# Eight-core macaron block on Trainium2: the low part of the probabilities of key tile 7 on GpSimd instead of VectorE

## The chip, the cores and the metric

The kernel runs on all 8 cores of one Trainium2 chip (trn2). Each core computes its own share and there is no exchange between cores. The metric is the device time of one execution in microseconds (us), which is that of the slowest core. Engines are named as in the profile: PE (TensorE matmul), PEld (TensorE weight load), DVE (VectorE), ACT (ScalarE), POOL (GpSimd), SP (SyncE).

## The reference, cut to what matters

A "macaron" block on x of shape (4, 1024, 256): half a feed-forward layer, attention, half a feed-forward layer. The attention has 16 heads with a latent of 64, and this is the part that the change touches:

```python
x = x + 0.5 * ffn(layernorm(x))
# attention, per head h:
scores = einsum('bqhd,bkhd->bhqk', query, key) * scale
probs  = softmax(scores, axis=-1)
ctx    = einsum('bhqk,bkhd->bqhd', probs, v)
x = x + einsum('bsc,oc->bso', ctx, out_w)
x = x + 0.5 * ffn(layernorm(x))
```

## The kernel before, in words

Two cores share one of the four batches; each owns 512 queries and builds the keys of all 1024 tokens. Float32 products are made with split operands: a tensor is rounded to a high part (`fp32r`), and the low part is the tensor minus the high part; a product then takes three matmuls. The probabilities are split too: `prob` is the exponential (f32), `p_hi` its rounded copy, and the low part `prob - p_hi` is stored as float16, in `even_lows` or `odd_lows` by the parity of the group.

The attention loop goes over NG = 16 groups n (0 to 15). A group is 256 queries of 2 heads, 512 columns. For each of the KT = 8 key tiles kt (128 keys) of a group:

- PE: `scores` (L1568), three matmuls of 512 columns into one half of `s_pair`.
- ACT: `exps` (L1067) writes `prob`, a ring of four buffers, so that the exponential of a key tile waits until the low part of the tile four before it is done; `round_off` (L1079) writes `p_hi`, one tile behind the exponential.
- the low part (`low_probabilities`, L833): `by_vector(n, kt)` says which engine makes it. Before the change DVE makes key tiles 3 and 7 (`DVE_LOWS`) and POOL the other six. In the last two groups (`late(n)`, n = 14 and 15) DVE makes both parts of tiles 1, 3, 5, 7 (`LATE_DVE`).
- PE: `context` (L1585), the high products, two key tiles at a time, LAG_P = 2 pairs behind the scores, so that the last two pairs of group n-1 are computed in group n.

Behind the last pair of a group PE runs `context_low` (L1597): eight float16 matmuls with all eight low parts. It waits for both semaphores that count low parts, `at.plo_g` (POOL) and `at.plo_v` (DVE). After it stand, in PE's order, a transpose of the maxima (L1554) and `project` (L1495), the queries of group n+3. The waits are written out by hand:

```python
def context_low(n):
    pe.wait_ge(at.plo_g, pool_lows(n, KT - 1))
    pe.wait_ge(at.plo_v, vector_lows(n, KT - 1))
```

Everything is written by hand, one program for each engine, each in a fixed order. DVE's order in group n (1 to 13) is: row maxima of group n+2, block 0 (`maxima`, `mx`, L1313, from PSUM); the low part (n-1, 7) (L833); `context_out` (`cT_lo`, L1367, one operand in PSUM); maxima block 1; `maxima_out` (`rotated`, L1340); `rotate` (`q_sb` and twice `rotated`, L1243, from PSUM); maxima block 2; the low part (n, 3); `normalise` (`ctx_tok`, L1356, L1359, L1361); maxima block 3; `low_queries` (`q_lo`, L839). PE's maxima matmuls (`pre_bank`, L1518) reuse one double bank, so each block waits for DVE's reduction of the block before.

POOL's order in group n is: low parts 0, 1, 2, then `rotate` (L927, an addition into `q_sb` that waits for DVE's `rotate`), then low parts 4, 5, 6; in group 11 two small instructions of a normalisation (L440, L442) stand ahead of them. In group 0 one split of output weights (L550) stands between. DVE also computes the statistics (L429, L434, group 10) and the normalised rows (L449, group 11) for the second feed-forward layer.

ACT's `context_copy` (`o_sb`, L1085) waits for `context_low`, and ACT's `latent_queries` (`q_sb`, L1024) for PE's `project`; DVE's `rotate` waits for that.

Of the kernel before, what the change touches and what calls it, by code (L numbers as in the profile page):

```python
# [56 lines left out]

NORMS = [0, 2, 4, 6] + [0, 2, 6, 4] + [0, 2]
KEYS, LAST = 4, 8
DVE_LOWS = (3, 7)  # L60
LATE_DVE = (1, 3, 5, 7)
SECOND_NORM = PAIRS + 2
PROB_BUFS, SPLIT_BUFS = 4, 8
# [13 lines left out]
def reach(eng, semaphore, value):  # L77
    if value > 0:
        eng.wait_ge(semaphore, value)
# [15 lines left out]
def late(n):  # L95
    return n >= NG - LEAD_M


def by_vector(n, kt):
    return kt in (LATE_DVE if late(n) else DVE_LOWS)  # L100

# [24 lines left out]
def pairs_through(n, kt):  # L126
    return (KT // 2) * n + kt // 2 + 1
# [150 lines left out]
def macaron(nc, x_in, gu_in, dn_in, scales_in, rows_in, kvd_in, qn_in, qp_in, kvu_in, ow_in, rope_in, qrope_in, out):  # L278
    x_dram = x_in.rearrange("(t p) d -> p t d", p=P)
    out_dram = out.rearrange("(t p) d -> p t d", p=P)  # L280
    with ExitStack() as top:
# [144 lines left out]
        def norm_stats(dve, m):  # L426
            s = m % 2
            for t in range(HT):
                ins = nc.vector.bn_stats(bn[:, s, t, :], x[:, NORMS[m] + t, :])  # L429
            ins.then_inc(ln.stats, 1)  # L430
            dve.wait_ge(ln.stats, m + 1)
            nc.vector.memset(step[:, :], 0.0)
            for t in range(HT):
                ins = nc.vector.bn_aggr(mv[:, s, t, :], bn[:, s, t, :])  # L434
            ins.then_inc(ln.aggr, 1)
# [391 lines left out]
        def low_probabilities(eng, vec, done, n, kt):  # L827
            if late(n) and by_vector(n, kt):
                eng.wait_ge(at.phi_v, vector_highs(n, kt))
            else:  # L830
                eng.wait_ge(at.phi, scalar_highs(n, kt))
            reach(eng, at.pv_lo, n - 1)
            vec.tensor_tensor(p_lo[n % 2][:, kt, :], prob[:, kt % PROB_BUFS, :],  # L833
                              f32(p_hi[:, kt % SPLIT_BUFS, :]), ALU.subtract).then_inc(done, 1)

        def low_queries(eng, vec, n):

            eng.wait_ge(at.qhi, n + 1)
            vec.tensor_tensor(q_lo[n % Q_BUFS][:, :, :], q_sb[:, :, :], f32(q_hi[n % Q_BUFS][:, :, :]), ALU.subtract  # L839
                              ).then_inc(at.qlo, 1)  # L840
# [9 lines left out]
        with nc.Block() as block:  # L850
# [310 lines left out]
            def _(dve):  # L1161
# [69 lines left out]
                def rotate(n):  # L1231

                    dve.wait_ge(at.qp, n + 1)
                    dve.wait_ge(at.qlat, n + 1)
                    dve.wait_ge(ld.qcs, 16 * (n // PAIRS + 1))
                    reach(dve, at.qhi, n)
                    reach(dve, at.qtok, n)
                    middle = LAT + HALF
                    for out, to, here, table in ((q_sb, slice(LAT, P), slice(LAT, P), 0),
                                                 (rotated, slice(LAT, middle), slice(middle, P), 1),  # L1240
                                                 (rotated, slice(middle, P), slice(LAT, middle), 1)):
                        rows_ = here.stop - here.start
                        ins = nc.vector.tensor_tensor(out[to, :, :], query_bank(n)[here, :].rearrange("p (h q) -> p h q", h=2),  # L1243
                                                      qcs[here, table, :].unsqueeze(1).to_broadcast([rows_, 2, HC]), ALU.mult)
                    ins.then_inc(at.rope, 1)
# [63 lines left out]
                def maxima(n, b):  # L1309
                    dve.wait_ge(at.pre, HG * (n - 1) + b + 1)  # L1310
                    if b == 0 and n >= 2:
                        dve.wait_ge(at.mT, n - 1)
                    nc.vector.reduce_max(mx[n % 2][:, b:b + 1], maxima_bank(n, b), AX).then_inc(at.mx, 1)  # L1313
# [24 lines left out]
                def maxima_out(n):  # L1338
                    dve.wait_ge(at.shhi, n + 1)
                    nc.vector.scalar_tensor_tensor(sh_lo, C_BANK[0:HG, 0:P], -1.0, f32(sh_hi),  # L1340
                                                   ALU.mult, ALU.subtract).then_inc(at.shlo, 1)

                def probabilities(n, kt):
                    if late(n):
                        dve.wait_ge(at.e, KT * n + kt + 1)
                        reach(dve, at.pv, pairs_through(n, kt - SPLIT_BUFS))
                        nc.vector.tensor_copy(p_hi[:, kt % SPLIT_BUFS, :], prob[:, kt % PROB_BUFS, :]
                                              ).then_inc(at.phi_v, 1)
                    low_probabilities(dve, nc.vector, at.plo_v, n, kt)

                def normalise(n):

                    dve.wait_ge(at.oT, n + 1)
                    reach(dve, at.cT, n - 1)
                    o_sum = ctx_tok[n % 2]
                    nc.vector.reduce_sum(o_sum[:, :, :], C_BANK.rearrange("q (b e l) -> q b l e", b=HG, e=2), AX  # L1356
                                         ).then_inc(at.sum, 1)
                    dve.wait_ge(at.sum, n + 1)
                    nc.vector.reciprocal(rec[:, :], o_sum[:, :, ONE]).then_inc(at.rec, 1)  # L1359
                    dve.wait_ge(at.rec, n + 1)  # L1360
                    nc.vector.tensor_tensor(o_sum[:, :, :], o_sum[:, :, :],  # L1361
                                            rec[:, :].unsqueeze(2).to_broadcast([P, HG, LAT]), ALU.mult
                                            ).then_inc(at.ctx, 1)

                def context_out(n):
                    dve.wait_ge(at.cT_hi, n + 1)
                    nc.vector.tensor_tensor(cT_lo[n % 2][:, :], C_BANK[:, 0:HC], f32(cT_hi[n % 2][:, :]), ALU.subtract  # L1367
                                            ).then_inc(at.cT_lo, 1)

                def residual(e):  # L1370
                    dve.wait_ge(at.op, PAIRS * (e + 1))
                    xs = x[:, HT * e:HT * (e + 1), :]
                    nc.vector.tensor_tensor(xs, Y_BANK.rearrange("p (t d) -> p t d", d=HID), xs, ALU.add
                                            ).then_inc(at.xres, 1)
# [30 lines left out]
                for n in range(NG):  # L1405
                    if n == 0:

                        maxima(1, 2)
                        maxima(1, 3)
                        maxima(2, 0)  # L1410
                        maxima(2, 1)
                        maxima_out(1)
                        rotate(LEAD_Q)
                        maxima(2, 2)
                        probabilities(0, 3)
                        maxima(2, 3)
                        low_queries(dve, nc.vector, LEAD_Q)
                        continue
                    ahead = n + LEAD_M < NG
                    if ahead:  # L1420
                        maxima(n + LEAD_M, 0)
                    probabilities(n - 1, 7)
                    if n >= 2:
                        context_out(n - 2)
                    if ahead:
                        maxima(n + LEAD_M, 1)
                    if by_vector(n, 1):
                        probabilities(n, 1)
                    if n + 1 < NG:
                        maxima_out(n + 1)  # L1430
                    if n + LEAD_Q < NG:
                        rotate(n + LEAD_Q)
                    if ahead:
                        maxima(n + LEAD_M, 2)
                    probabilities(n, 3)
                    normalise(n - 1)
                    if by_vector(n, 5):
                        probabilities(n, 5)
                    if ahead:
                        maxima(n + LEAD_M, 3)  # L1440
                    if n + LEAD_Q < NG:
                        low_queries(dve, nc.vector, n + LEAD_Q)
                    if n == PAIRS + 1:
                        residual(0)
                    if n == SECOND_NORM:
                        dve.wait_ge(at.xres, 1)
                        nc.vector.memset(step[:, :], 0.0)
                        norm_stats(dve, LAST)
                    if n == SECOND_NORM + 1:
                        norm_apply(dve, LAST)  # L1450
                    if n == SECOND_NORM + 3:
                        norm_low(dve, LAST)
# [377 lines left out]
```

## Time and profile before

| what | us |
|---|---|
| median of 3 runs | 356.64 (356.02 to 359.05) |
| the profiled execution | 356.61 |
| span of its slowest core (core 1), first to last instruction | 354.7 |
| around the span | 1.9 |
| spans of the eight cores | 348.8 to 354.7 |

The profile is one execution, read on core 1. The attention loop runs from about 105 us to 326 us in it; before it come the loads, the first feed-forward layer and the keys, behind it the second feed-forward layer. A timeline row gives the start and the duration of an instruction, and in brackets how long its engine was idle before it and what ended that. PE matmuls are pipelined: the next one starts before the shown end of the one before, so that starts are compared and not ends.

### The profile page before, as it was taken

The page shows a single profiled execution, that of the slowest core. Times are in us where ns is not written, and L with a number is a line of the kernel's source. Part 1 is how long each engine was busy: PE and PEld are TensorE (multiplying, and loading weights), DVE is VectorE, ACT ScalarE, POOL GpSimd, SP SyncE. Part 2 cuts the span into 40 slices and gives each one's busy share as a digit, 9 for nine tenths or more (in the row PEclk, how much of TensorE's full clock was granted, in tenths as well). Part 3 has the DMA queues.
Part 4 walks back from the last instruction along what each step waited for, and adds up shares of the span by engine and source line. Part 5 has one row for each costly group of instructions (what it writes and reads, how often), then busy time and mean ns, then how long its engine had stood idle before and what let it go on. Part 6 is the DMA issues. An engine that isn't in the chain of part 4 may idle for free.

```text
span 354.7 us, 5649 instructions; the slowest of 8 cores (348.8 to 354.7 us)
## 1 busy us (share of the span) xinstructions
PE 326.9 (92%) x1860; PEld 260.4 (73%) x1860; DVE 269.4 (76%) x439; ACT 231.8 (65%) x423; POOL 212.3 (60%) x192
## 2 busy tenths in 40 slices
PE   5879796999879999999999999999999899999997
PEld 5857785888637676776776777867767577778986
DVE  3398779468896877978879779779788797885632
ACT  2636432252448988878879788788788688876432
POOL 3326416466637967858659668677596486543513
PEclk9699899899989999999999999999999999999999
DMA  6999100000000000000000000000000000000000
GB/s 111 310 316 339 66 2 0 12 5 1 3 0 2 0 0 3 0 0 2 15 2 2 0 2 1 1 2 0 0 2 2 2 0 0 2 1 2 0 31 31
DMA packets 5340, 11.30 MB, mean 32 GB/s; under 512 B 640, under 2 KB 4288, under 8 KB 4672
## 3 DMA queue, kind: packets, MB, share of 16 engines
q1 hardware_dynamic: 4608, 10.36, 9.1%
q10 hardware_dynamic: 704, 0.60, 1.2%
q8 instruction: 15, 0.25, 0.3%
q14 instruction: 13, 0.11, 0.1%
HBM read 10.36 MB, written 0.52 MB: 31 GB/s over the span
## 4 chain that ended last, share of the span: by engine, by line
PE 49%; DVE 30%; issue 6%; POOL 5%; ACT 4%; DMA 4%; SPq 1%; DVEq 0%; POOLq 0%; ACTq 0%
DVE mx L1313 9%; PE s_pair L1568 8%; PE pair L1495 6%; DVE rotated L1243 5%; PE pre_bank L1518 5%; PE pair L1597 4%; PE pair L1585 4%; DMA kvu<-in_kvu 4%; PE pair L579 3%; PE bank L595 3%; DVE q_sb L1243 3%; POOL odd_lows L833 2%; PE pre_bank L579 2%; PE pre_bank L668 2%; DVE xn L449 2%
## 5 line engine op out<-in xcount | busy, mean ns | idle before, releaser
L1067 ACT ACTIVATE prob<-s_pair,raise_p 128x512 f32<-128x512 f32 x128 | 88.0, 689 | 30.4 <-PE s_pair L1568 22.6
L1313 DVE TENSOR_REDUCE mx<-pre_bank 128x1 f32<-128x1024 f32 x58 | 70.6, 1217 | 6.7 <-PE pre_bank L1518 6.2
L1079 ACT ACTIVATE p_hi<-prob 128x512 fp32r<-128x512 f32 x120 | 75.5, 629 | 0.0
L833 POOL TENSOR_TENSOR odd_lows<-prob,p_hi 128x512 f16<-128x512 f32 x46 | 66.8, 1467 | 14.5 <-ACT p_hi L1079 13.5
L833 POOL TENSOR_TENSOR even_lows<-prob,p_hi 128x512 f16<-128x512 f32 x46 | 66.0, 1447 | 13.3 <-ACT p_hi L1079 11.4
L1568 PE MATMUL s_pair<-q_hi,kst_lo 128*128 128x512 f32 x128 | 51.9, 406 | 0.5 <-issue 0.3
L1568 PE MATMUL s_pair<-q_hi,kst_hi 128*128 128x512 f32 x128 | 50.1, 392 | 0.0
L1568 PE MATMUL s_pair<-q_lo,kst_hi 128*128 128x512 f32 x128 | 50.1, 392 | 0.0
L927 POOL TENSOR_TENSOR q_sb<-q_sb,rotated 64x512 f32<-64x512 f32 x16 | 20.6, 1287 | 42.6 <-DVE rotated L1243 42.5
L1518 PE MATMUL pre_bank<-kst_hi,q_hi 128*128 128x512 f32 x116 | 38.1, 410 | 7.9 <-DVE mx L1313 7.9
L1585 PE MATMUL pair<-p_hi,vst 128*128 128x512 f32 x128 | 39.8, 392 | 0.0
L1518 PEld LDWEIGHTS pre_bank<-kst_hi,q_hi 128*128 128x128 f32 x116 | 20.4, 189 | 19.0 <-issue 11.2
L640 POOL TENSOR_TENSOR h_lo<-hid,h_hi 128x512 fp32r<-128x512 f32 (+1 forms) x12 | 17.3, 1446 | 20.2 <-ACT h_hi L619 20.1
L1568 PEld LDWEIGHTS s_pair<-q_hi,kst_lo 128*128 128x128 f32 x128 | 24.1, 188 | 5.5 <-issue 1.1
L1568 PEld LDWEIGHTS s_pair<-q_hi,kst_hi 128*128 128x128 f32 x128 | 24.0, 188 | 5.4
L1585 PEld LDWEIGHTS pair<-p_hi,vst 128*128 128x128 f32 x128 | 23.9, 188 | 5.1
L1568 PEld LDWEIGHTS s_pair<-q_lo,kst_hi 128*128 128x128 f32 x128 | 24.1, 189 | 3.3
L1243 DVE TENSOR_TENSOR q_sb<-pair,qcs 64x512 f32<-64x512 f32 x14 | 9.7, 694 | 15.9 <-ACT q_sb L1024 15.2
L1243 DVE TENSOR_TENSOR rotated<-pair,qcs 32x512 f32<-32x512 f32 x28 | 19.4, 693 | 0.4
L833 DVE TENSOR_TENSOR even_lows<-prob,p_hi 128x512 f16<-128x512 f32 x18 | 18.7, 1040 | 0.4
L833 DVE TENSOR_TENSOR odd_lows<-prob,p_hi 128x512 f16<-128x512 f32 x18 | 17.5, 971 | 0.7 <-ACT p_hi L1079 0.4
L697 POOL TENSOR_TENSOR h_lo<-hid,h_hi 128x256 fp32r<-128x256 f32 (+1 forms) x12 | 8.8, 737 | 14.4 <-ACT h_hi L692 14.4
(243 smaller groups left out, 803.0 us busy)
## 6 DMA issues: line engine op xcount, KB each, us to landing
qn_raw<-in_qn SPq DMA_DIRECT2D x2, 1024.0 KB, 15.0
ow_raw<-in_ow SPq DMA_DIRECT2D x1, 2048.0 KB, 16.2
kvu<-in_kvu SPq DMA_DIRECT2D x1, 1024.0 KB, 13.6
qp_raw<-in_qp SPq DMA_DIRECT2D x1, 1024.0 KB, 13.4
dn_raw<-in_dn SPq DMA_DIRECT2D x1, 640.0 KB, 17.2
gu_raw<-in_gu SPq DMA_DIRECT2D x2, 256.0 KB, 7.8
gu_raw<-in_gu SPq DMA_DIRECT2D x1, 512.0 KB, 10.6
x<-in_x SPq DMA_DIRECT2D x1, 512.0 KB, 16.2
```

The costliest lines, as they stand in the source:

```text
L579: ins = pe.matmul(dst[:, tok], a[:, k, col:col + P], b[:, k, tok], start=(n == 0), stop=(n == len(terms) - 1))
L640: nc.gpsimd.tensor_tensor(h_lo[0:r, j, :], hid[0:r, j % 2, :], f32(h_hi[0:r, j, :]), ALU.subtract).then_inc(f.hlo, 1)
L833: vec.tensor_tensor(p_lo[n % 2][:, kt, :], prob[:, kt % PROB_BUFS, :], f32(p_hi[:, kt % SPLIT_BUFS, :]), ALU.subtract).then_inc(done, 1)
L927: nc.gpsimd.tensor_tensor(q_sb[LAT:P, :, :], q_sb[LAT:P, :, :], rotated[LAT:P, :, :], ALU.add).then_inc(at.qtok, 1)
L1067: nc.scalar.activation(prob[:, kt % PROB_BUFS, :], S_BANK[kt % 2], ACT.Exp, bias=raise_p[:, :], scale=SCALE).then_inc(at.e, 1)
L1079: nc.scalar.activation(p_hi[:, kt % SPLIT_BUFS, :], prob[:, kt % PROB_BUFS, :], ACT.Copy).then_inc(at.phi, 1)
L1243: ins = nc.vector.tensor_tensor(out[to, :, :], query_bank(n)[here, :].rearrange("p (h q) -> p h q", h=2), qcs[here, table, :].unsqueeze(1) ...
L1313: nc.vector.reduce_max(mx[n % 2][:, b:b + 1], maxima_bank(n, b), AX).then_inc(at.mx, 1)
L1495: ins = pe.matmul(query_bank(n)[:, h * HC:(h + 1) * HC], w[:, k, 2 * a + h, :], m[:, k, tok], start=(i == 0), stop=(i == len(terms) - 1))
L1518: ins = pe.matmul(maxima_bank(n, b)[:, e * 512:(e + 1) * 512], block_of(q_hi[n % Q_BUFS], b), kst_hi[:, e * 512:(e + 1) * 512], start=True ...
L1568: ins = pe.matmul(S_BANK[kt % 2], a[:, keys], b[:, :, :].rearrange("p h q -> p (h q)"), start=(t == 0), stop=(t == 2))
L1585: ins = pe.matmul(O_BANK, vst[:, kt, :], p_hi[:, kt % SPLIT_BUFS, :], start=(kt == 0), stop=False, skip_group_check=True)
```

## The change

Key tile 7 leaves the list of low parts that DVE makes; the call on DVE stays for the groups in which `by_vector` is still true of it (14 and 15).

```diff
-DVE_LOWS = (3, 7)
+DVE_LOWS = (3,)
@@ block.vector, group n >= 1
-                    probabilities(n - 1, 7)
+                    if by_vector(n - 1, 7):
+                        probabilities(n - 1, 7)
```

The counts `vector_lows` and `pool_lows`, on which PE, ACT and POOL wait, follow from `by_vector`. 14 low parts (groups 0 to 13) move: 14 instructions of 128x512 leave DVE and 14 are added to POOL. On DVE, one whole group as it stood in the program before (the maxima from block 0 of one group to block 0 of the next):

```order
172 L1313 TENSOR_REDUCE mx<-pre_bank 128x1
173 L833 TENSOR_TENSOR odd_lows<-prob,p_hi 128x512
174 L1367 TENSOR_TENSOR cT_lo<-bank,cT_hi 128x256
175 L1313 TENSOR_REDUCE mx<-pre_bank 128x1
176 L1340 SCALAR_TENSOR_TENSOR rotated<-bank,rotated 4x128
177 L1243 TENSOR_TENSOR q_sb<-pair,qcs 64x512
178 L1243 TENSOR_TENSOR rotated<-pair,qcs 32x512 x2
179 L1313 TENSOR_REDUCE mx<-pre_bank 128x1
180 L833 TENSOR_TENSOR even_lows<-prob,p_hi 128x512
```

and a group of the same place now:

```order
181 L1313 TENSOR_REDUCE mx<-pre_bank 128x1
182 L1367 TENSOR_TENSOR cT_lo<-bank,cT_hi 128x256
183 L1313 TENSOR_REDUCE mx<-pre_bank 128x1
184 L1340 SCALAR_TENSOR_TENSOR rotated<-bank,rotated 4x128
185 L1243 TENSOR_TENSOR q_sb<-pair,qcs 64x512
```

Between the reduction of block 0 and `cT_lo` no low part stands any longer; the low part of key tile 3 (in the row numbered 180 before) stays where it was.

On POOL, from the end of group 0 to the low parts of group 2 (x3 or x4 counts the instructions; even and odd are the parity of the group; L927 is `rotate`):

```order
-L833 TENSOR_TENSOR even_lows<-prob,p_hi 128x512 x3
+L833 TENSOR_TENSOR even_lows<-prob,p_hi 128x512 x4
 L833 TENSOR_TENSOR odd_lows<-prob,p_hi 128x512 x3
 L927 TENSOR_TENSOR q_sb<-q_sb,rotated 64x512
-L833 TENSOR_TENSOR odd_lows<-prob,p_hi 128x512 x3
+L833 TENSOR_TENSOR odd_lows<-prob,p_hi 128x512 x4
 L833 TENSOR_TENSOR even_lows<-prob,p_hi 128x512 x3
```

The low part of tile 7 now stands behind that of tile 6 of its own group, and ahead of tiles 0, 1 and 2 of the next group and of the next `rotate`.

## Rows read from the trace of the kernel before

**Rows 1.** Windows: stretch, us; busy PE, PEld, DVE, ACT, POOL (count); PEclk, DMA, GB/s.
```profile
138.00:250.00 112.00, 108.02 (x590) 84.29 (x588) 94.17 (x122) 90.66 (x170) 80.41 (x57) 1.00 0.01 3
```

**Rows 2.** Chain of waits in order of time, one group: start, us, what.
```profile
203.80 0.70 PE pre_bank L1518 x2
...
207.54 1.05 PE pair L1597 x8
...
210.27 0.60 ACT q_sb L1024
```

**Rows 3.** Timeline of DVE around the low part of tile 7.
```profile
190.57 1.23 DVE L1313 TENSOR_REDUCE mx<-pre_bank 128x1 f32<-128x1024 f32 x1 [0.29 <-PE pre_bank L1518]
191.72 1.72 DVE L833 TENSOR_TENSOR odd_lows<-prob,p_hi 128x512 f16<-128x512 f32 x1
...
197.00 0.69 DVE L1243 TENSOR_TENSOR q_sb<-pair,qcs 64x512 f32<-64x512 f32 x1 [1.27 <-ACT q_sb L1024]
...
200.39 0.69 DVE L833 TENSOR_TENSOR even_lows<-prob,p_hi 128x512 f16<-128x512 f32 x1
```

**Rows 4.** Timeline of POOL over the same group.
```profile
189.66 1.78 POOL L833 TENSOR_TENSOR odd_lows<-prob,p_hi 128x512 f16<-128x512 f32 x1
191.59 1.31 POOL L833 TENSOR_TENSOR even_lows<-prob,p_hi 128x512 f16<-128x512 f32 x1
...
199.25 1.29 POOL L927 TENSOR_TENSOR q_sb<-q_sb,rotated 64x512 f32<-64x512 f32 x1 [3.14 <-DVE rotated L1243]
```

**Rows 5.** Timeline of PE and PEld at context_low, tile 7 held long by DVE.
```profile
192.90 0.63 PE L1585 MATMUL pair<-p_hi,vst 128*128 128x512 f32 x2
193.58 1.05 PE L1597 MATMUL pair<-odd_lows,vst 128*64 128x512 f16 x8
...
193.55 0.60 PEld L1597 LDWEIGHTS pair<-odd_lows,vst 128*64 128x64 f16 x8 [0.46 <-issue]
```

**Rows 6.** DVE and PE in the group whose tile 7 was short.
```profile
262.10 0.68 DVE L833 TENSOR_TENSOR even_lows<-prob,p_hi 128x512 f16<-128x512 f32 x1
...
262.81 0.62 PE L1585 MATMUL pair<-p_hi,vst 128*128 128x512 f32 x2
263.36 1.05 PE L1597 MATMUL pair<-even_lows,vst 128*64 128x512 f16 x8
```

**Rows 7.** PE at context_low, first and last of the eight long cases.
```profile
150.99 0.61 PE L1585 MATMUL pair<-p_hi,vst 128*128 128x512 f32 x2
151.67 1.05 PE L1597 MATMUL pair<-even_lows,vst 128*64 128x512 f16 x8
...
248.76 0.61 PE L1585 MATMUL pair<-p_hi,vst 128*128 128x512 f32 x2
249.45 0.84 PE L1597 MATMUL pair<-odd_lows,vst 128*64 128x512 f16 x6
```

**Rows 8.** Timeline of ACT: rounding of tile 7, and the exponential that waits for its low part.
```profile
189.77 0.64 ACT L1079 ACTIVATE p_hi<-prob 128x512 fp32r<-128x512 f32 x1
...
193.53 0.69 ACT L1067 ACTIVATE prob<-s_pair,raise_p 128x512 f32<-128x512 f32 x1 [0.37 <-DVE odd_lows L833]
```

**Rows 9.** End of group 0: POOL and PEld.
```profile
118.04 4.59 POOL L833 TENSOR_TENSOR even_lows<-prob,p_hi 128x512 f16<-128x512 f32 x3
122.63 1.74 POOL L833 TENSOR_TENSOR odd_lows<-prob,p_hi 128x512 f16<-128x512 f32 x1
...
123.88 0.57 PEld L1597 LDWEIGHTS pair<-even_lows,vst 128*64 128x64 f16 x8 [0.35 <-issue]
```

**Rows 10.** End of groups 12 and 13: POOL and PE.
```profile
286.12 4.79 POOL L833 TENSOR_TENSOR even_lows<-prob,p_hi 128x512 f16<-128x512 f32 x3
...
297.72 1.74 POOL L833 TENSOR_TENSOR odd_lows<-prob,p_hi 128x512 f16<-128x512 f32 x1 [2.05 <-ACT p_hi L1079]
300.08 2.54 POOL L833 TENSOR_TENSOR odd_lows<-prob,p_hi 128x512 f16<-128x512 f32 x2 [0.61 <-ACT p_hi L1079]
...
304.67 0.62 PE L1597 MATMUL pair<-odd_lows,vst 128*64 128x512 f16 x4
```

## The prediction, as put on record before the changed kernel ran

> **What bounds the kernel now.** I read the page first (busy shares), then the chain of waits in order of time, then the windows, then the timelines of one group, engine by engine, and last the places where a group is not like the others.
>
> The windows show the steady part of the attention loop [rows 1]: of 112.00 us PE is busy 108.02, DVE 94.17, ACT 90.66, POOL 80.41, and the granted clock is full (1.00). No engine but PE is near its limit, and PE's figure counts overlapped ends, so the busy times alone do not say what a moved instruction is worth. The chain does [rows 2]. In each group it runs along PE from the first maxima matmul (203.80) through the scores to context_low (207.54) and project, goes to ACT (210.27), to DVE's rotate, on DVE through the low part of tile 3, normalise and the last maxima, and back to PE. The low part of tile 7 is not a link of its own in it, unlike that of tile 3 (200.39 [rows 3]). So the question is whether the low part of tile 7 holds a link by ending late.
>
> It does, by a little. On DVE it begins at 191.72 and takes 1.72 us, where that of tile 3 takes 0.69 [rows 3]. POOL has a low part of its own from 191.59, for 1.31 us, to 192.90 [rows 4]; 192.90 to DVE's end at 193.44 is 0.54: DVE stood still until POOL was through. PE's weight load for context_low starts at 193.55, 0.11 after that end, and its first matmul at 193.58, 0.68 after the start of the last pair of high products (192.90) [rows 5]. How long is this distance when nothing is late? In the group in which the low part of tile 7 took 0.68 us and ended at 262.78, it is 263.36 - 262.81 = 0.55 [rows 6]. The distance is 0.67 to 0.69 in eight groups, 2 to 9, the first with 151.67 - 150.99 = 0.68 and the last with 249.45 - 248.76 = 0.69 [rows 7], and 0.54 to 0.56 in the others. From the first to the last of these eight it is 97.78 us over seven groups, a period of 13.97 us.
>
> **What is removed from DVE.** 14 low parts. In groups 2 to 9 each costs PE 0.68 - 0.55 = 0.13 us, and this is all that its removal gives, because everything else that waits for it has slack: the exponential of tile 3 of the next group (193.53, idle 0.37 for DVE [rows 8]) runs earlier, but the next thing that ACT owes to the chain waits for context_low; and behind the low part DVE has cT_lo, the maxima of block 1 and maxima_out, and then stands idle 1.27 us for ACT [rows 3], so what it does earlier it waits for longer. I take 8 x 0.13 = 1.04 us, on the condition that POOL's low part is there in time. In the six other groups the removal gives nothing. Bounds of this term: nothing, if the 0.13 has another reason; and 8 x 0.68 = 5.4 us, if the whole uncovered duration were in the chain, which rows 6 speak against.
>
> **What is added to POOL, steady groups.** The low part of tile 7 stands behind that of tile 6, which ends at 189.66 + 1.78 = 191.44 [rows 4]. Its input is there: the rounding of tile 7 ends at 189.77 + 0.64 = 190.41 [rows 8]. It should take 1.29 us, as POOL's undisturbed instructions of this width do (rotate's 1.29 and the low part's 1.31 [rows 4]), and end at 192.75; with 0.11 the weight load could start at 192.86. Unheld it starts at 193.55 - 0.13 = 193.42. That is 0.56 us of room, and context_low waits for POOL no more than it now does for DVE in rows 6. Longest seen is 1.78 for tile 6 at 189.66 [rows 4]; with that it ends at 193.22, the load could start at 193.33, and it still fits. The exponential of the next group's tile 3 (193.53 now [rows 8]) needs it too, and finds it done.
>
> Queued behind it on POOL are tiles 0, 1 and 2 of the next group and rotate. Tile 0 moves from 191.59 to about 192.75, tile 2 ends at 192.75 + 3 x 1.31 = 196.7, and rotate starts at 199.25 after 3.14 us idle [rows 4], so 2.5 us are left. The exponentials that wait for tiles 0 to 2 through the ring of four are those of tiles 4 to 6; they stand behind ACT's q_sb, which releases DVE at 197.00 [rows 3]. No cost.
>
> At this place two pages of the Trainium skill bear. VectorE's low part took 1.72 us against 0.69 because POOL's instruction was under way: the trace shows a wait for the end of that instruction, not a slowdown. The Trainium skill, "SBUF — State Buffer", section "Who interferes with whom", states that a DVE instruction with two SBUF inputs and a GpSimd instruction that reads SBUF exclude each other for the whole instruction, and that DVE instructions with at most one SBUF input are free of it; by that rule the trace agrees (1.72). By it the new POOL low part would not be held, as DVE has only PSUM reductions and cT_lo there, and the sum stays the same.
>
> The price per piece rises: 0.69 us on DVE against 1.29 on POOL. The Trainium skill, "GPSIMD Engine Reference", section "Engine selection", sends elementwise work with two inputs to VectorE, GpSimd being about twice as slow; the trace agrees (1.29 against 0.69, 1.9 times). By that rule alone the change costs; what it would come to here is the third case below.
>
> **First group.** POOL has no room at the end of group 0. Tiles 4 to 6 end at 118.04 + 4.59 = 122.63, where tile 0 of group 1 starts at once [rows 9]. Tile 7 now takes this place, ends at 122.63 + 1.29 = 123.92, and the weight load can start at 124.03, where it started at 123.88 unheld [rows 9]: +0.15. With the 1.78 above it would be +0.64; with nothing lost between the instructions about +0.1. I take 0.15, because VectorE's own low part, which stretched POOL's instruction at 122.63 to 1.74, is gone from there.
>
> **Groups 12 to 15.** At the end of group 12 tile 6 ends at 286.12 + 4.79 = 290.91. Tile 7 and the next group's tiles 0 to 2 are four times 1.29 behind it, to 296.1; the low part after these waits for ACT until 297.72, idle 2.05 [rows 10]. Hidden, 1.6 us left. At the end of group 13 POOL is through at 300.08 + 2.54 = 302.62, tile 7 ends at about 304.05, and context_low comes at 304.67 [rows 10]. Hidden by 0.5 us. Tile 0 of group 14 stands behind it and may be pushed, by 1.29 us at most; if its cover fails, that is the price, and I count nothing. Groups 1, 10 and 11 I take to have the room of the steady ones.
>
> **Sum.** The profiled execution: 356.61 - 1.04 + 0.15 = 355.7 us. It lies 0.03 from the median of the runs, so the same number stands for the median. The change of 0.9 us is a quarter of what can be told: about 1% (3.6 us) is what a measurement of this kernel separates from no change.
>
> **Rivals.** First, no gain: the 0.13 us are PE's own, or come back in another wait of the loop, such as the one of the first maxima matmul. For it: 0.13 is small beside a chain with many links. Against it: eight groups have it with a late low part, and none without. Then only the first group's +0.15 counts, up to +0.64: 356.8 us, up to 357.3.
>
> Second, DVE is the bound: its removed work counts in full, because DVE holds a large part of the chain. 14 x 0.69 = 9.7 us, 346.9; with groups 2 to 9 alone 5.4 us, 351.2. For it: DVE is busy 84% in rows 1. Against it: the low part is followed by 1.27 us idle on DVE, and rows 6 show what a short one is worth.
>
> Third, slower: POOL takes DVE's place as the one that context_low waits for. The stretch is POOL's rotate (199.25 [rows 4], released by DVE), then four low parts. If the four are all held by DVE as tile 6 is, 1.78 each, the last ends at 199.25 + 1.29 + 4 x 1.78 = 207.66 and the weight load starts at 207.77, where context_low stands at 207.54 now [rows 2] and its load 0.03 ahead of it, at 207.51: +0.26. It decides as soon as this stretch is longer than I work out by 0.56 us. Over 13 groups this is 3.4 us, with the first group's 0.64 it gives 360.6 us. For it: three such low parts take 4.79 us [rows 10] for 3.87 us of work. Against it: the DVE instructions that hold them are ahead of the place, and one of the holders leaves.
>
> Fourth, that the low part of tile 7 still runs on DVE is excluded by the order of instructions.
>
> **How the numbers follow.** Forecast 0.77, no gain 0.13, DVE the bound 0.04, slower 0.06. The forecast lies within 1% and so does no gain. Of the slower case half goes beyond 3.6 us. So faster by over 1%: 0.04; within 1%: 0.93; slower: 0.03. For the range I take the forecast with the bounds of its first-group term (355.7 to 356.2), the no-gain case up to 357.3, and on the other side what a few more tenths in the eight groups would be; the runs of before spread from 356.02 to 359.05 about their median, so 0.6 us below is natural. 354.5 to 357.4 us.
>
> **What would show it.** Right: context_low starts 0.55 us behind the last high pair in all groups from 1 to 13, the period goes from 13.97 to 13.84 us, POOL's low part of tile 7 takes about 1.3 us and ends near 0.6 us before PE asks, POOL's idle before rotate falls from 3.14 to about 1.9 us, no low part on DVE is longer than 0.7 us before group 14, and the chain has the same links. The first group shows +0.15 at its context_low. Wrong: a context_low released by POOL in the steady groups (third case), a distance of 0.68 that stays, a wait of the maxima matmul longer by what was gained, or a period shorter than 13.8 us (second case).

## The result and the profile after

The kernel before took 356.35 us and the changed kernel 355.22 us (medians of 20 runs each; the changed kernel's lie between 354.36 and 357.02). The ratio is taken from fast runs alone, without one run of before in a slower state (373.28 us): 0.9971, with a 95% interval of 0.9958 to 0.9984. Of 356.35 us that is 1.03 us less, between 0.6 and 1.5: a real gain, and less than the 1% that was to count as faster.

The profiled execution of the changed kernel took 354.36 us, which is 2.25 us below that of before. Not all of this is the change. Here is where it went, from the starts of context_low in the PE timelines of both (core 1 before, core 5 after, the slowest of each):

| stretch between starts of context_low | before, us | after, us | difference |
|---|---|---|---|
| group 0 to 1 | 13.82 | 13.83 | +0.01 |
| group 1 to 9 (eight periods) | 111.74 | 110.80 | -0.94 |
| group 9 to 10 | 13.91 | 13.94 | +0.03 |
| group 10 to 11 | 15.73 | 15.58 | -0.15 |
| group 11 to 14 | 35.49 | 35.53 | +0.04 |
| group 0 to 14 | 190.69 | 189.68 | -1.01 |

The loop gives 1.01 us. Ahead of it, context_low of group 0 comes at 122.79 instead of 123.89, but this point varies: in e1 and e7 below, whose programs differ from before only behind the low parts of group 0, it is 123.59 and 122.47. So the one pair of profiled executions shows twice the gain, while the timed ratio (1.03) and the loop (1.01) agree.

First the windows of the steady stretch, on the changed kernel's slowest core. (Behind L1422 the line numbers of the changed kernel are one higher than before; in the files of the experiments they differ by a few.) The columns are those of [rows 1]: busy PE, PEld, DVE, ACT, POOL with their counts, then the clock.

```profile
138.00:250.00 112.00, 108.45 (x597) 84.68 (x596) 82.75 (x114) 90.41 (x170) 89.74 (x66) 1.00 0.01 3
```

Against [rows 1] DVE has lost 11.4 us and POOL has gained 9.3. In work, DVE lost eight instructions that take 0.69 us unheld, 5.5 us. They had lasted 1.50 to 1.72 us each: the rest of the 11.4 is mostly time in which DVE stood still beside a running POOL instruction, which the trace counts as busy. The loop became shorter by less than a tenth of what DVE lost. PE, at full clock, is as busy as before.

The chain of waits in order of time, one group (start, us, what):

```profile
192.09 0.98 PE pair L1598 x8
...
194.75 0.60 ACT q_sb L1024
...
198.83 0.70 DVE even_lows L833
...
202.25 0.70 PE pre_bank L1519 x2
```

The links are the same as in [rows 2]; what has gone is a delay ahead of the first of these lines. The timelines of DVE and of POOL show how. DVE:

```profile
202.99 1.23 DVE L1313 TENSOR_REDUCE mx<-pre_bank 128x1 f32<-128x1024 f32 x1 [0.29 <-PE pre_bank L1519]
204.22 0.42 DVE L1367 TENSOR_TENSOR cT_lo<-bank,cT_hi 128x256 fp32r<-128x256 f32 x1
205.51 1.22 DVE L1313 TENSOR_REDUCE mx<-pre_bank 128x1 f32<-128x1024 f32 x1 [0.87 <-PE pre_bank L1519]
```

POOL over the same group:

```profile
197.68 1.29 POOL L927 TENSOR_TENSOR q_sb<-q_sb,rotated 64x512 f32<-64x512 f32 x1 [2.71 <-DVE rotated L1243]
199.05 6.05 POOL L833 TENSOR_TENSOR even_lows<-prob,p_hi 128x512 f16<-128x512 f32 x4
205.08 3.76 POOL L833 TENSOR_TENSOR odd_lows<-prob,p_hi 128x512 f16<-128x512 f32 x3
```

Between the reduction and cT_lo there is no low part on DVE, and nothing takes its place: DVE waits 0.87 us for PE before the next maxima instead. On POOL tiles 4 to 7 are one block of four that ends at 199.05 + 6.05 = 205.10, where the next one starts. PE asks for the result later, as the PE and weight-load timelines show:

```profile
205.32 0.63 PE L1586 MATMUL pair<-p_hi,vst 128*128 128x512 f32 x2
205.88 1.05 PE L1598 MATMUL pair<-even_lows,vst 128*64 128x512 f16 x8
...
205.88 0.57 PEld L1598 LDWEIGHTS pair<-even_lows,vst 128*64 128x64 f16 x8 [0.37 <-issue]
```

From the last high pair to context_low it is 205.88 - 205.32 = 0.56 us, against 0.68 in [rows 5]. It is 0.56 in all eleven groups 1 to 11. The profile puts the wait of the load down to "issue", which is no proof by itself: it did so in [rows 5] too. The times decide. Before, the load started 0.11 to 0.12 us behind the end of DVE's tile 7 in each of groups 2 to 9, and 0.20 us or more behind it in the other groups up to 13: in those eight DVE was the one that released it. Now POOL is through 0.78 us before the load. Where POOL does release this load (group 0 below, e5 and e6), the load starts 0.05 to 0.06 us behind POOL's end, so the room is 0.78 - 0.05, about 0.7 us.

In group 0 there is no room. The timeline of POOL and PEld there, in answer to [rows 9]:

```profile
122.70 2.52 POOL L833 TENSOR_TENSOR odd_lows<-prob,p_hi 128x512 f16<-128x512 f32 x2
122.79 0.57 PEld L1598 LDWEIGHTS pair<-even_lows,vst 128*64 128x64 f16 x8 [0.41 <-POOL even_lows L833]
```

Here the load is released by POOL, whose block of four low parts ends at 116.89 + 5.84 = 122.73, 0.06 us before it. The last high pair started at 122.19, so the distance is 0.60 instead of 0.55: a price of 0.05 us.

Group 11 is the one where the time fell and the prediction had not said so. DVE normalises two rows there (L449, x to xn), and the maxima matmul behind them waits. Timelines of DVE and PE:

```profile
271.95 2.68 DVE L449 TENSOR_SCALAR xn<-x,mv,rs 128x256 f32<-128x256 f32 x2
...
275.81 0.73 PE L1519 MATMUL pre_bank<-kst_hi,q_hi 128*128 128x512 f32 x2 [1.48 <-DVE mx L1313]
```

The same two rows of the kernel before:

```profile
273.96 2.82 DVE L449 TENSOR_SCALAR xn<-x,mv,rs 128x256 f32<-128x256 f32 x2
...
277.97 0.73 PE L1518 MATMUL pre_bank<-kst_hi,q_hi 128*128 128x512 f32 x2 [1.61 <-DVE mx L1313]
```

The pair of xn instructions became 0.14 us shorter, and PE's wait 0.13.

### The profile page after: what moved, and what is told of

Read it like the earlier page. It is cut to its first block, busy times and chain, and to the rows that moved or that the text cites. A ratio compares the mean times of both kernels' runs of the same rounds, so it can differ in the third digit from the quotient of the medians.

```text
span 352.6 us, 5649 instructions; the slowest of 8 cores (348.6 to 352.6 us)
## 1 busy us (share of the span) xinstructions
PE 325.8 (92%) x1860; PEld 258.8 (73%) x1860; DVE 252.5 (72%) x425; ACT 230.9 (65%) x423; POOL 227.2 (64%) x206
## 4 chain that ended last, share of the span: by engine, by line
PE 50%; DVE 30%; issue 6%; POOL 5%; DMA 4%; ACT 4%; SPq 1%; DVEq 0%; POOLq 0%; ACTq 0%
DVE mx L1313 9%; PE s_pair L1569 8%; PE pair L1496 6%; DVE rotated L1243 5%; PE pre_bank L1519 5%; PE pair L1598 4%; PE pair L579 4%; PE pair L1586 4%; DMA kvu<-in_kvu 4%; PE pre_bank L579 3%; DVE q_sb L1243 3%; DVE xn L449 3%; PE pre_bank L668 2%; POOL odd_lows L833 2%; PE bank L595 2%
## 5 line engine op out<-in xcount | busy, mean ns | idle before, releaser
L833 POOL TENSOR_TENSOR odd_lows<-prob,p_hi 128x512 f16<-128x512 f32 x53 | 74.0, 1419 | 10.6 <-ACT p_hi L1079 10.0
L833 POOL TENSOR_TENSOR even_lows<-prob,p_hi 128x512 f16<-128x512 f32 x53 | 74.2, 1423 | 5.7 <-ACT p_hi L1079 4.6
L927 POOL TENSOR_TENSOR q_sb<-q_sb,rotated 64x512 f32<-64x512 f32 x16 | 20.6, 1287 | 38.2 <-DVE rotated L1243 38.1
L640 POOL TENSOR_TENSOR h_lo<-hid,h_hi 128x512 fp32r<-128x512 f32 (+1 forms) x12 | 16.0, 1331 | 21.2 <-ACT h_hi L619 21.2
L612 ACT ACTIVATE sg<-pair,scales 128x512 f32<-128x512 f32 (+1 forms) x12 | 8.1, 686 | 14.1 <-PE pair L579 14.1
L1496 PE MATMUL pair<-own_hi,wq_lo 128*128 128x256 f32 x56 | 17.0, 304 | 0.0
```

What stands on the lines that cost most here:

```text
L640: nc.gpsimd.tensor_tensor(h_lo[0:r, j, :], hid[0:r, j % 2, :], f32(h_hi[0:r, j, :]), ALU.subtract).then_inc(f.hlo, 1)
L927: nc.gpsimd.tensor_tensor(q_sb[LAT:P, :, :], q_sb[LAT:P, :, :], rotated[LAT:P, :, :], ALU.add).then_inc(at.qtok, 1)
L1496: ins = pe.matmul(query_bank(n)[:, h * HC:(h + 1) * HC], w[:, k, 2 * a + h, :], m[:, k, tok], start=(i == 0), stop=(i == len(terms) - 1))
```

## The experiments

Theory: what counts is one wait. DVE's low part of tile 7 started just behind POOL's tile 0 of the next group, stood still until that was through, and made context_low 0.13 us late in groups 2 to 9. Rivals: DVE's time itself is what counts; or the gain comes from elsewhere. Distances below are from the start of the last high pair to the start of context_low; periods are an eighth of the time from context_low of group 1 to that of group 9. The kernel before was timed again beside each set of runs: 355.71 us beside e1 to e4, 355.86 beside e5 to e8, 356.17 beside e9 and e10. So compare the ratios, not the microseconds. The diffs are cut to what matters; what they leave out is said in words.

**e1. Nothing moved; POOL waits for DVE's tile 7 before its tile 0.** Before, with this in POOL's loop:

```diff
+                        if kt == 0 and 1 <= n < NG - 1:
+                            pool.wait_ge(at.plo_v, vector_lows(n - 1, KT - 1))
                         if not by_vector(n, kt):
                             low_probabilities(pool, nc.gpsimd, at.plo_g, n, kt)
```

> The kernel before, with one wait added: GpSimd holds tile 0 of a group until VectorE's low part of tile 7 of the group before is done. No work moves. Theory (tile 7 on VectorE is late only because it waits for GpSimd's tile 0): VectorE's low part takes 0.69 us instead of 1.72, context_low comes 0.55 us behind the last high pair in groups 2 to 9 instead of 0.68, 8 x 0.13 = 1.0 us less; and in group 11 the two normalised rows are no longer held by GpSimd either (2.8 us to about 1), which gives up to 1.3 us more: 354.0 to 355.3 us. Rival (the gain is that VectorE has less work): no work left VectorE, so no gain, 356.3 us.

Measured: 354.1 us, ratio 0.9945 (0.9927 to 0.9963). The period is 13.84 us and the distance 0.54 to 0.56 in groups 0 to 11, with all the work still on DVE. DVE's and POOL's timeline at tile 7:

```profile
191.04 0.68 DVE L833 TENSOR_TENSOR odd_lows<-prob,p_hi 128x512 f16<-128x512 f32 x1
...
191.80 3.77 POOL L833 TENSOR_TENSOR even_lows<-prob,p_hi 128x512 f16<-128x512 f32 x3 [1.04 <-DVE odd_lows L833]
```

0.68 us instead of 1.72, and POOL starts after it. From group 1 to 9 it is 248.10 - 137.41 = 110.69 us, 1.05 below before where the change gives 0.94: the whole gain of the steady groups comes without moving any work. The ratio is lower than the change's because of group 11, where POOL now stands still while DVE does its rows:

```profile
272.62 1.70 DVE L449 TENSOR_SCALAR xn<-x,mv,rs 128x256 f32<-128x256 f32 x2
```

1.70 us instead of 2.82, and from group 10 to 11 it is 14.60 us instead of 15.73. The expectation had said about 1 us for the pair. It is 1.70 because only the second of the two runs free (0.40 us); the first takes 1.37 us beside POOL's tile 6.

**e4. The change, with idle work in the place of tile 7 on DVE.** Two reductions of constants that nobody reads. (Left out: the declaration of `spare` and of its semaphore.)

```diff
+                    if by_vector(n - 1, 7):
+                        probabilities(n - 1, 7)
+                    else:
+                        reach(dve, spare_done, n - 1)
+                        nc.vector.reduce_max(spare[:, 0:2], f32(gu_hi[:, :, 0:512]), AX)
+                        nc.vector.reduce_max(spare[:, 2:3], f32(gu_hi[:, 0, 0:512]), AX).then_inc(spare_done, 1)
```

> The change, and in place of each low part of tile 7 two reductions of constants in SBUF on VectorE (1024 and 512 columns, about 1.8 us together, more than the 1.72 that left). Nothing waits for them and they have one SBUF input. Theory (VectorE has idle time there: 0.86, 1.01 and 1.26 us in three waits): same as the change, 355.2 us within 0.5. Rival (VectorE's work counts): 14 x 0.7 to 1.8 us more, 365 to 380 us.

Measured: 354.43 us, ratio 0.9959 (0.9937 to 0.9980), no slower than the change (0.9971), as expected. DVE's timeline:

```profile
189.33 1.21 DVE L1428 TENSOR_REDUCE spare<-gu_hi 128x2 f32<-128x1024 f32 x1
190.45 0.68 DVE L1429 TENSOR_REDUCE spare<-gu_hi 128x1 f32<-128x512 f32 x1
191.05 0.42 DVE L1369 TENSOR_TENSOR cT_lo<-bank,cT_hi 128x256 fp32r<-128x256 f32 x1
191.38 1.22 DVE L1315 TENSOR_REDUCE mx<-pre_bank 128x1 f32<-128x1024 f32 x1
192.96 0.28 DVE L1342 SCALAR_TENSOR_TENSOR rotated<-bank,rotated 4x128 fp32r<-4x128 f32 x1 [0.36 <-ACT rotated L1057]
```

1.9 us more per group on DVE, more than the held low part had taken, and the period stays 13.83: what they use is the idle time before the maxima (0.87) and most of that before L1340 (1.01 in the changed kernel, 0.36 here). DVE's time at this place, up to this amount, is worth nothing.

**e7. The change in groups 2 to 9 alone.**

```diff
 def by_vector(n, kt):
-    return kt in (LATE_DVE if late(n) else DVE_LOWS)
+    return kt in (LATE_DVE if late(n) else DVE_LOWS if 2 <= n <= 9 else (3, 7))
```

> The change in groups 2 to 9 alone; groups 0, 1 and 10 to 13 as before. Theory: the eight groups carry the gain, 1.0 us, 355.3 us when the kernel before takes 356.3; context_low of group 0 comes 0.55 us behind the last high pair instead of 0.60, and from context_low of group 10 to that of group 11 it is 15.7 us instead of 15.6. Rival (all 14 carry it alike): 8/14 of it, 355.8 us, period of the eight 13.9 us.

Measured: 355.35 us, ratio 0.9983 (0.9964 to 1.0001). The profile has the eight periods in 110.77 us (change 110.80), the distance of group 0 back at 0.55, and 15.72 from group 10 to 11. So each piece stands in the groups where it was sought. By the timed ratio the run is only 0.6 us below before; its interval holds the 0.9 us of the profile, and no gain as well, so the timing alone decides nothing here.

**e5 and e6. How much room POOL has.** The change, and POOL does part of tile 7's low part once more ahead of it: 256 columns in e5, all 512 in e6 (the diff is that of e5; in e6 0:256 is 0:512 in all three places; the declaration of the semaphore is left out).

```diff
+            if kt == 7 and not late(n):
+                nc.gpsimd.tensor_tensor(p_lo[n % 2][:, kt, 0:256], prob[:, kt % PROB_BUFS, 0:256],
+                                        f32(p_hi[:, kt % SPLIT_BUFS, 0:256]), ALU.subtract).then_inc(spare_done, 1)
+                eng.wait_ge(spare_done, n + 1)
             vec.tensor_tensor(p_lo[n % 2][:, kt, :], prob[:, kt % PROB_BUFS, :],
```

> The change, and GpSimd makes the first half of tile 7's low part (256 of 512 columns) once more ahead of it, in groups 0 to 13: about 0.8 us more. Theory (GpSimd has 0.56 us of room at context_low, and behind it time to spare until rotate): context_low comes 0.1 to 0.25 us later in groups 1 to 10, 0.8 in group 0: 357 to 359 us, context_low released by GpSimd. Rival (no room, GpSimd's work counts in full): 14 x 0.8, 366 us. Rival (GpSimd's time does not matter at all): 355.2 us.

> The same with the whole of tile 7's low part made twice, about 1.3 us more on GpSimd. Theory: beyond the room each microsecond counts, so context_low comes 0.65 to 0.8 us later in groups 1 to 10, 1.3 in group 0: 363 to 366 us; the difference to the half is 6 to 7 us. Rival (in full from the first): 373 us. Rival (does not matter): 355.2 us.

Measured: e5 355.65 us, ratio 0.9999 (0.9985 to 1.0013); e6 363.28 us, ratio 1.0207 (1.0183 to 1.0230). POOL's and PEld's timeline in e5:

```profile
204.87 0.74 POOL L835 TENSOR_TENSOR even_lows<-prob,p_hi 128x256 f16<-128x256 f32 x1
205.69 1.30 POOL L838 TENSOR_TENSOR even_lows<-prob,p_hi 128x512 f16<-128x512 f32 x1
...
207.04 0.57 PEld L1603 LDWEIGHTS pair<-even_lows,vst 128*64 128x64 f16 x8 [0.48 <-POOL even_lows L838]
```

and in e6:

```profile
208.84 1.28 POOL L835 TENSOR_TENSOR even_lows<-prob,p_hi 128x512 f16<-128x512 f32 x1
210.20 1.28 POOL L838 TENSOR_TENSOR even_lows<-prob,p_hi 128x512 f16<-128x512 f32 x1
...
211.53 0.57 PEld L1603 LDWEIGHTS pair<-even_lows,vst 128*64 128x64 f16 x8 [1.01 <-POOL even_lows L838]
```

The load of context_low is now released by POOL, 0.05 us behind its end (205.69 + 1.30 = 206.99 in e5, 210.20 + 1.28 = 211.48 in e6). The added time, start to start, is 205.69 - 204.87 = 0.82 us in e5 and 1.36 in e6; the distance grows by 0.10 to 0.11 and by 0.64 to 0.67. The difference is 0.7 us both times: that is the room. The period goes from 13.85 to 13.95 and 14.50, one for one with the distance. In e6 the eight periods add 5.2 us to the change, group 0's distance of 1.93 adds 1.3 and groups 9 to 14 add 1.6, together 8.1 of the 8.4 us that the ratios differ by. The time of e6 was expected (363 to 366 us), that of e5 was not: it is 355.65 us, where 357 to 359 had been expected. The distances came as forecast, 0.10 us in the steady groups (the lower end) and 0.80 in group 0, but from group 10 to 11 it is 15.04 us instead of 15.58, because the two rows of L449 take 2.13 us there instead of 2.68. This is the third rival of the prediction, made to happen: it exists, and in groups 1 to 9 the change stays 0.7 us short of it.

**e3 and e2. Tile 3 on POOL too.** The prediction had read the low part of tile 3 as a link of the chain. e3 is before with `DVE_LOWS = (7,)`, e2 the change with `DVE_LOWS = ()`; both with the following (left out: the call for tile 3 of group 0 goes too, and in e2 PE's wait for DVE's low parts is skipped while there are none)

```diff
-                    probabilities(n, 3)
+                    if by_vector(n, 3):
+                        probabilities(n, 3)
                     normalise(n - 1)
```

> Tile 3 on GpSimd and tile 7 on VectorE: the other one of the two low parts is moved, in groups 0 to 13. Theory: 13 x up to 0.6 us, as tile 3 is a link of the chain, and the 0.13 of tile 7 stays or grows, since the stretch is shorter: 348 to 351 us. Rival (both tiles are worth the same): 355.3 us.

> The change, and the low part of tile 3 on GpSimd as well (groups 0 to 13). Theory (only what holds a link of the chain counts): tile 3 stands in the chain with 0.62 us per group, and the matmul unit idles 0.6 us there for VectorE, so that 13 groups give up to 7.8 us, less what GpSimd's longer stretch of rotate and four low parts takes back: 347.5 to 350 us, period 13.3 us. Rival (any low part that leaves VectorE gives the same, 1.0 us per 14): 354.3 us. Second rival (GpSimd becomes the bound at context_low): 356 us or more, with context_low released by GpSimd.

Measured: e3 356.11 us, ratio 1.0007 (0.9988 to 1.0025); e2 355.63 us, ratio 0.9998 (0.9979 to 1.0018). Both expectations fell. DVE's and POOL's timeline in e2:

```profile
200.04 1.23 DVE L1313 TENSOR_REDUCE mx<-pre_bank 128x1 f32<-128x1024 f32 x1
201.18 0.68 DVE L1356 TENSOR_REDUCE ctx_tok<-bank 128x256 f32<-128x512 f32 x1
201.90 0.18 DVE L1359 RECIPROCAL rec<-ctx_tok 128x4 f32<-128x4 f32 x1
202.11 1.42 DVE L1361 TENSOR_TENSOR ctx_tok<-ctx_tok,rec 128x256 f32<-128x256 f32 x1
203.45 1.21 DVE L1313 TENSOR_REDUCE mx<-pre_bank 128x1 f32<-128x1024 f32 x1
...
201.96 5.72 POOL L833 TENSOR_TENSOR even_lows<-prob,p_hi 128x512 f16<-128x512 f32 x4
```

With the low part gone, L1361 comes 0.15 us behind the start of POOL's tile 4 and is held: 1.42 us, where it took 0.59. From the start of one maxima reduction to the next, this stretch is 203.45 - 200.04 = 3.41 us; in the changed kernel it is 200.89 - 197.57 = 3.32. The period is 13.91 us against 13.85. The link was there, but what lay behind it grew by as much. It is the same in e3: L1361 takes 1.42 us there too, and the period is 13.95 us against 13.97 before.

**e8. The same with POOL's tile 4 held back until L1361 (L1363 in this run's file) is through.** e2 and

```diff
+                        if kt == 4 and n and not late(n):
+                            pool.wait_ge(at.ctx, n)
```

> Tiles 3 and 7 on GpSimd as in the run with both, and GpSimd holds tile 4 until VectorE's normalise is through. In the run with both, VectorE's multiplication in normalise (L1361) took 1.42 us instead of 0.59, and this ate what the removal of tile 3 gave. New theory (it waited for GpSimd's tile 4, which VectorE's low part of tile 3 had kept back before): with the wait L1361 takes 0.43 to 0.6 us, the period falls by 0.6 to 0.8 us, 347 to 350 us, unless GpSimd's four low parts then end too late for context_low (351 to 353 us). Rival (L1361 is slow for another reason, or the loop has another bound near 13.9 us): 355 us.

Measured: 357.20 us, ratio 1.0032 (1.0011 to 1.0052). This fell as well. DVE's timeline:

```profile
199.43 0.42 DVE L1363 TENSOR_TENSOR ctx_tok<-ctx_tok,rec 128x256 f32<-128x256 f32 x1
...
201.54 1.54 DVE L839 TENSOR_TENSOR q_lo<-q_sb,q_hi 128x512 fp32r<-128x512 f32 x1 [0.50 <-ACT q_hi L1033]
```

The wait moved to a later instruction: L1363 is free (0.42), but q_lo is held (1.54 for 0.68) and late, and POOL's block ends late too: the distance is 0.70 to 0.72 in groups 2 to 8, so the room of 0.7 is used up. What is left is a period of 13.74 us in groups 1 to 8, 0.11 below the change. Groups 8 to 12 lose more than that (14.19, 14.52, 17.04 and 15.76 us for 13.84, 13.94, 15.58 and 14.27). No run tests why. The trace shows that in groups 9, 10 and 11 DVE has work of its own (L1375; L429 and L434; L449) between the held q_lo and the next maxima, which groups 5 to 8 do not have, and that PE waits up to 2.5 us for one of these maxima, where it waits 1.5 us in the changed kernel.

**e9. The change, with POOL's tile 7 of group 11 held until the rows are normalised.**

```diff
+                        if n == SECOND_NORM + 1 and kt == 7:
+                            pool.wait_ge(ln.xn, LAST + 1)
```

> The change, and in group 11 alone GpSimd holds tile 7 until VectorE has the normalised rows (L449). Theory: the rows take about 1.7 us instead of 2.7, from context_low of group 10 to that of group 11 it is 14.6 us instead of 15.6, and the whole is the change less 1.0 us: 0.994 of the kernel before, the same as the run in which GpSimd held tile 0 without moving work, which would split that run's gain into 1.0 us in groups 2 to 9 and 1.0 in group 11. Rival (that run's extra gain came from elsewhere): 0.997, as the change.

Measured: 354.08 us, ratio 0.9940 (0.9927 to 0.9952), as expected. DVE's timeline:

```profile
272.14 1.70 DVE L449 TENSOR_SCALAR xn<-x,mv,rs 128x256 f32<-128x256 f32 x2
```

1.70 us for 2.68, and 14.60 us from group 10 to 11 for 15.58. The 0.98 us of this one place is as much as the change gives in eight groups. (A sum of the loop's pieces, -1.01 - 0.98 = -1.99 us, agrees with the timed -0.60% of 356.17, -2.1 us.) The first of the two rows still takes 1.38 us beside POOL's tile 6, and only the second runs in 0.40; whether the first can be freed too was not tested.

**e10. e9 with tile 3 on POOL and tile 4 held, in groups 1 to 8 alone.** Left out: the wait of e9, and DVE's and PE's edits of e2.

```diff
-    return kt in (LATE_DVE if late(n) else DVE_LOWS)
+    return kt in (LATE_DVE if late(n) else () if 1 <= n <= 8 else DVE_LOWS)
...
+                        if kt == 4 and 1 <= n <= 8:
+                            pool.wait_ge(at.ctx, n)
```

> As the run before, and in groups 1 to 8 tile 3 on GpSimd too, with the hold of tile 4 until normalise is through (the run that did this in 14 groups had a period of 13.74 us there against 13.85, and lost it in groups 9 to 13). Theory: 8 x 0.11 = 0.9 us less than the run before, 0.9915 of the kernel before, context_low 0.70 us behind the last high pair in these groups, with GpSimd as its releaser. Rival (the loss of that run is not tied to groups 9 to 13): 0.994 or more.

Measured: 353.48 us, ratio 0.9922 (0.9909 to 0.9936), 2.8 us below before and the lowest ratio of all, as expected (0.9915). Its interval overlaps that of e9, so the timing alone does not separate the two; in the profiles the loop of e10 is 0.68 us shorter. It keeps e8's periods (13.71 to 13.75) and leaves out its losses. Who holds context_low in it, from the waits of PEld between 140 and 240 us (us in total, times, longest):

```profile
PEld pair L1603 <- POOL even_lows L833: 2.0, 4, 0.5
PEld pair L1603 <- POOL odd_lows L833: 1.5, 3, 0.5
```

Seven of seven are released by POOL: the room is used up, as in e5 and e6, where POOL's time beyond it counted in full.

## Why the prediction was right, and where its numbers were off

The forecast was 355.7 us, a change of -0.9 from the profiled 356.61; measured were -1.03 us by the ratio, and -1.01 in the loop. The mechanism was right: a late low part of tile 7 in eight groups. That the sum came within 0.2 us is in part luck. The steady groups gave 0.10 us less than its term and group 0 cost 0.10 less than its term, which cancel, and group 11 gave 0.15 that it had put at nothing. By its own steps:

- **0.13 us in each of eight groups, 1.04 in all: right, a tenth smaller.** The distance went from 0.68 to 0.56 and the period from 13.97 to 13.85 us; so each group gave 0.12 and the eight periods 0.94. e1 and e7 show that it is this wait, and e4 that it is not DVE's time. (The forecast's 0.54 to 0.56 for all other groups leaves out group 15, which the change does not touch: 0.70 before and 0.72 after, released by POOL.)
- **Room on POOL, 0.56 us: the step was right, its size 0.7.** Three things make the difference. The forecast put tile 7 on POOL at 1.29 us behind tile 6; back to back these instructions start every 1.25 us (three in 3.76), and it ends 205.10 - 197.68 = 7.42 us behind the start of rotate where 7.48 was worked out. The unheld load starts 0.56 us behind the last high pair and not 0.52. And behind POOL's end it can start after 0.05 us; the 0.11 of the forecast was measured behind an end of DVE. Together that is 0.16: 0.72 us, which is what e5 and e6 measured.
- **Group 0, +0.15 us: right in sign, +0.05 in size.** The same 1.25 us, and a load that began 0.06 us after the end of tile 7 and not 0.11, are 0.09 of the 0.10 between them.
- **POOL's idle before rotate, 3.14 to about 1.9: it became 2.71.** Before, POOL had waited for ACT's rounding twice between tiles 0 and 2 (0.35 and 0.24 us); now it starts later and finds the input done, so the added tile took half of its time from these two pauses. It cost nothing either way.
- **Groups 10 and 11 like the steady ones: missed for group 11, -0.15 us.** That group has instructions of DVE, L449, that POOL holds. Tile 7 follows tile 6 there without a gap and is through 2.5 us behind the start of L449; the tile 0 that held DVE before was through 2.7 us behind it.
- **Groups 12 to 14: nothing, as forecast** (0.04 us over three stretches).
- **The low part of tile 3 as a link: a reading of the chain that did not hold as a price.** It was no term of the sum, but it stood behind the argument. e2 and e3 show that removing it gives nothing, because L1361 moves into POOL's way. Here a link of the chain was not worth its length, because what came next could not run earlier unhindered.

The Trainium skill, "SBUF — State Buffer", section "Who interferes with whom", says that a VectorE instruction with two SBUF inputs and a GpSimd instruction that reads SBUF exclude each other for the whole instruction. The runs agree: 1.72 us beside a running POOL instruction, 0.68 when POOL was held (e1), 1.42 for L1361 beside POOL's tile 4 (e2) and 0.42 without it (e8). The same section of the Trainium skill frees an instruction with at most one SBUF input only outside the 2-port modes, a condition that the prediction left out, and says that `tensor_scalar` can enter these modes. L449 is a `tensor_scalar` with one tensor and was held (1.38 us against 0.40): this is the term of group 11 that the prediction put at nothing. And by the Trainium skill, "GPSIMD Engine Reference", section "Engine selection", work of this kind belongs on VectorE, GpSimd being about twice as slow; the durations agree (1.29 against 0.69). The time does not follow them, because the 0.69 was not on the path, only the delay by which tile 7 ended late, and POOL's 1.29 fits into the room.

Left open: how much of e7's smaller timed gain is noise, and why e8 loses in groups 8 to 12.

## What to carry to other kernels

Ask of a removed instruction not how long it is but what waits for its end, and take the size from groups of the same kernel in which that wait is missing: eight groups with 0.68 beside others with 0.55 gave their part of the result to 0.1 us. Where two engines hold each other's instructions, look at which starts first by a tenth of a microsecond: a wait that orders them (e1, one at each group, or e9, one in the whole kernel) was worth as much as moving the work, and removing one collision can make the next, as e2 and e8 did. Measure the room on the engine that takes the work over before giving it more.

## What the runs showed of the hardware

- DVE instructions with one tensor and per-partition scalars (L449, 128x256 f32) are held by POOL as those with two tensors are: 2.68 to 2.82 us for two beside POOL's block, 1.70 where POOL's next tile was held back until they were through (e1, e9). There the second took 0.40 us and the first, beside a running tile, still 1.38.
- Where two of these instructions met, the later one ended only after the running one, and the trace shows the wait as part of its duration: L1361 takes 0.42 us alone (e8) and 1.42 behind a POOL instruction of 1.29 us that started 0.15 us ahead of it (e2).
- POOL's undisturbed low parts, 1.27 to 1.30 us each by the trace, start every 1.25 us when they stand back to back.
- From the shown end of a low part to the start of the weight load that waited for it: 0.11 to 0.12 us when DVE made it (before, groups 2 to 9), 0.05 to 0.06 when POOL did (e5, e6, and group 0 of the change).
- DVE's reductions of PSUM ran beside POOL's blocks at 1.21 to 1.23 us, and the idle ones of SBUF in e4 at 1.21 and 0.68: none was held.
